# Alignment distances with context rows on the partitions, and one transfer per lane and direction

**Profile.** The page is one execution under the profiler, slowest core; times in us unless marked ns, Lnnn a source line. Parts: engine busy times, 40 slices in busy tenths (PEclk is TensorE's granted clock), DMA queues, the critical chain, the costliest instruction groups (busy, mean ns, idle before and its releaser), DMA issues.

```text
span 343.5 us, 5533 instructions; the slowest of 8 cores (339.4 to 343.5 us)
## 1 busy us (share of the span) xinstructions
PE 234.2 (68%) x1805; PEld 188.8 (55%) x1805; DVE 217.2 (63%) x1125; ACT 98.2 (29%) x288; POOL 26.7 (8%) x67
## 2 busy tenths in 40 slices
PE   5999999999999998889960000000260569899972
PEld 4856668899899776685840000000250239799751
DVE  0376753545343676464476999999999887553554
ACT  0467840522211778433333000000000001231660
POOL 2000001000003520101102000000000000002500
PEclk9999999999999999999995555555585557999997
DMA  7998999400005900000000000000100000000000
GB/s 171 293 325 271 294 319 310 103 0 2 0 2 158 309 26 0 3 2 0 3 2 10 17 7 1 1 0 2 27 16 0 0 1 2 0 2 1 1 2 8
DMA packets 11999, 23.09 MB, mean 67 GB/s; under 512 B 3385, under 2 KB 5569, under 8 KB 11586
## 3 DMA queue, kind: packets, MB, share of 16 engines
q1 hardware_dynamic: 11970, 22.73, 22.3%
HBM read 22.04 MB, written 0.07 MB: 64 GB/s over the span
## 4 chain that ended last, share of the span: by engine, by line
PE 49%; DVE 33%; issue 8%; ACT 4%; DMA 2%; POOL 2%; SPq 0%; POOLq 0%; DVEq 0%; ACTq 0%
PE bank L293 7%; PE bank L688 7%; DVE arena L1203 7%; DVE best L1199 6%; PE bank L353 6%; DVE best L1193 5%; PE bank L674 4%; PE bank L369 4%; DVE arena L1374 3%; PE bank L565 3%; PE bank L1466 2%; PE bank L391 2%; ACT probs L446 2%; PE bank L1477 2%; DMA arena<-w_wk 2%
## 5 line engine op out<-in xcount | busy, mean ns | idle before, releaser
L293 PE MATMUL bank<-ident 128*128 128x128 f32 x332 | 47.8, 303 | 72.0 <-DVE arena L1203 69.9
L293 PEld LDWEIGHTS bank<-ident 128*128 128x128 f32 x332 | 44.9, 215 | 73.4 <-issue 70.3
L353 PE MATMUL bank<-work 128*128 128x256 f32 (+1 forms) x160 | 31.8, 391 | 0.0
L1193 DVE TENSOR_TENSOR best<-arena 64x16 f32<-64x16 f32 x158 | 26.7, 169 | 7.9 <-DMA arena<-arena 2.1
L688 PE MATMUL bank<-xnT,arena 128*128 128x256 f32 x128 | 29.2, 381 | 0.6 <-DVE work L755 0.6
L1203 DVE TENSOR_TENSOR_SCAN arena<-best,arena 64x17 f32<-64x17 f32 x158 | 29.2, 185 | 0.1
L446 ACT ACTIVATE probs<-logit,nmx 128x256 f32<-128x256 f32 x48 | 24.0, 501 | 16.6 <-DVE nmx L487 16.6
L286 POOL TENSOR_TENSOR rstd<-ve,neghalf 128x2 f32<-128x2 f32 (+1 forms) x8 | 5.2, 646 | 273.0 <-DVE ve L277 273.0
L353 PEld LDWEIGHTS bank<-work 128*128 128x128 f32 (+1 forms) x160 | 23.0, 188 | 5.8 <-issue 2.9
L688 PEld LDWEIGHTS bank<-xnT,arena 128*128 128x128 f32 x128 | 23.7, 190 | 4.0 <-DVE work L755 1.0
L369 PE MATMUL bank<-ident,probs 128*128 128x128 f32 x160 | 22.6, 278 | 3.4 <-ACT probsT L456 1.7
(11 more groups left out here) (290 smaller groups left out, 398.3 us busy)
## 6 DMA issues: line engine op xcount, KB each, us to landing
arena<-w_g SPq DMA_DIRECT2D x1, 2176.0 KB, 13.9
arena<-w_u SPq DMA_DIRECT2D x1, 2176.0 KB, 19.0
arena<-w_d SPq DMA_DIRECT2D x1, 2176.0 KB, 23.7
arena<-w_w SPq DMA_DIRECT2D x1, 2048.0 KB, 18.3
arena<-w_gate SPq DMA_DIRECT2D x1, 1792.0 KB, 14.0
arena<-w_up SPq DMA_DIRECT2D x1, 1792.0 KB, 18.6
arena<-w_wk SPq DMA_DIRECT2D x1, 512.0 KB, 5.9
arena<-w_wq SPq DMA_DIRECT2D x1, 512.0 KB, 8.5
```

The source lines that it names most:

```text
L293: pe.matmul(bk[:, 0:P], ident[:, :], ident[:, :], start=True, stop=True)
L353: last = pe.matmul(scores_at[u % 4][:, n * S:(n + 1) * S], qh, kh, start=True, stop=True)
L1193: dve.tensor_tensor(best[:, s % 2, 1:BW], cost3[:, s, 1:BW], cost3[:, s, 0:W], ALU.min).then_inc(sm_["best_ready"], 1)
```

**Timings so far.**

| what | value |
|---|---|
| time, median of 3 runs (range) | 345.59 us (345.31 to 345.61) |
| span of the profiled execution, slowest core | 343.5 us |
| granted clock, median of die 0 and die 1 | 0.844 and 0.845 |
| VectorE busy | 217.2 us (63% of the span) |
| TensorE busy | 234.2 us (68%) |
| ScalarE busy | 98.2 us (29%) |
| GpSimd busy | 26.7 us (8%) |
| DMA packets | 11999 |
| in the chain that ended last, the sweep's lines L1203, L1199 and L1193 | 7%, 6%, 5% of the span |

**Task.**

```python
def _pairwise_euclidean(a, b):          # a: context rows, b: layernorm(x) rows
    aa = jnp.sum(a * a, axis=-1)[:, None]
    bb = jnp.sum(b * b, axis=-1)[None, :]
    return jnp.sqrt(jnp.maximum(aa + bb - 2.0 * (a @ b.T), 0.0))
...
# cost of the warping
r = d_ij + jnp.minimum(jnp.minimum(up, left), diag)
...
x = x + _L2_xattn_ref(ctx_1024, _layernorm(x, axis=-1))
```

**Patch.** Distances are computed with the 128 context rows of a direction on the partitions and the 256 tokens on the columns, both directions side by side. The row norms become a per-partition scalar (`aa`), the token norms are added by a product with ones, -2 is folded into a copy of the context (`m2c`). VectorE refines the first direction and GpSimd the reversed one. Each lane and direction has a transfer of its own, which collects 16 columns from 128 partitions into one partition; SyncE issues those of the first direction, ScalarE those of the reversed one. The sweep waits for both. Two memsets of `XN2` at the start and two fields of the constant pack go.

```diff
+            for d in range(NDIR):
+                act.mul(m2c[:, d * HR:(d + 1) * HR], CX[:, d * S:d * S + HR], -2.0).then_inc(sm_["m2c_ready"], 1)
...
         def dist_pe(pe):
-            ln_pe(pe, 4, bT[1], 13, 2)
...
-            for c in range(W):
-                for r, half, d in quarters:
...
-                    last = pe.matmul(bS[c // 8][r:r + LANES, (c % 8) * DQ:(c % 8 + 1) * DQ],
-                                     XN2[:, o:o + (LANES - 1) * W + 1:W], CX[:, i:i + DQ], start=True, stop=True)
...
+            for t in range(nt):
+                pe.wait_ge(sm_["xn_ready"], sum(LN_TILES[:4]) + t + 1)
+                v = xn[:, t * D:(t + 1) * D]
+                pe.transpose((bLN, bY)[t][:, 0:P], v, ident[:, :]).then_inc(sm_["xnT_full"], 1)
+                pe.transpose(bO[t][:, 0:P], v, ident[:, :]).then_inc(sm_["xnT_again"], 1)
...
+            for t in range(nt):
+                lo, hi = t * P, (t + 1) * P
+                pe.wait_ge(sm_["xf_ready"], t + 1)
+                for d in range(NDIR):
+                    pe.matmul(bS[d][:, lo:hi], m2c[:, d * HR:(d + 1) * HR], xnT[:, lo:hi], start=True, stop=False)
+                pe.wait_ge(sm_["sqx_ready"], t + 1)
+                for d in range(NDIR):
+                    last = pe.matmul(bS[d][:, lo:hi], ones[:, 0:P], sqx[:, lo:hi], start=False, stop=True)
+                    if t == nt - 1:
+                        last.then_inc(sm_["d_full"], 1)
...
+                act.activation(sqx[:, t * P:(t + 1) * P], bO[t][:, 0:P],
+                               ACT.Square).then_inc(sm_["sqx_ready"], 1)
+            for d in range(NDIR):
+                act.wait_ge(sm_["d_pos"], d + 1)
+                act.activation(dinv[:, d * S:(d + 1) * S], d2[:, d * S:(d + 1) * S], ACT.Ln,
                                bias=tiny[:, :]).then_inc(sm_["d_ln"], 1)
...
+                dve.tensor_scalar(d2[:, d * S:(d + 1) * S], src[:, ::-1] if d else src, aa[:, d:d + 1], 0.0,
+                                  ALU.add, ALU.max).then_inc(sm_["d_pos"], 1)
...
+        def refine_pool(pool, link):
+
+            a, y, t = (v[:, S:2 * S] for v in (d2, dinv, dtmp))
+            pool.wait_ge(sm_["d_inv"], 2)
+            link(pool.tensor_tensor(t, a, y, ALU.mult))
+            link(pool.tensor_tensor(a, t, y, ALU.mult))
+            link(pool.tensor_scalar(a, a, -0.5, 1.5, ALU.mult, ALU.add))
+            pool.tensor_tensor(dnat[:, S:2 * S], a, t, ALU.mult).then_inc(sm_["turned_done"], 1)
...
-        def skew(eng):
+        def skew(eng, d):
 
             eng.wait_ge(sm_["dpad_set"], 1)
-            eng.wait_ge(sm_["d_done"], NDC + 1)
+            eng.wait_ge(sm_["turned_done" if d else "d_done"], 1)
             for n, (lo, hi) in enumerate(SKEW):
                 for k in range(lo, hi):
-                    eng.dma_start(dskew[k:Q:LANES, LAG * k * BW:(LAG * k + DQ) * BW], dnat[k:Q:LANES, :]) \
-                        .then_inc(sm_[f"skew{n}"], 16)
-            for k in range(K):
-                eng.dma_start(dskew[k:Q:LANES, (LAG * k + DQ) * BW:(LAG * k + HR) * BW], dnat[Q + k:2 * Q:LANES, :]) \
-                    .then_inc(sm_["lower"], 16)
+                    lane = d * LANES + k
+                    rows = v3(dskew, BW)[lane:lane + 1, LAG * k:LAG * k + HR, 1:BW]
+                    eng.dma_start(rows, dnat[:, d * S + k * W:d * S + (k + 1) * W]).then_inc(sm_[f"skew{n}"], 16)
...
-                        dve.wait_ge(sm_[f"skew{n}"], 16 * (hi - lo))
-                if s == DQ:
-                    dve.wait_ge(sm_["lower"], 16 * K)
+                        dve.wait_ge(sm_[f"skew{n}"], 16 * NDIR * (hi - lo))
...
-            skew(sp)
+            skew(sp, 0)
...
             dist_act(act)
+            skew(act, 1)
             l3_context_act(act)
```

More of the change, by code:

```diff
@@ L59 @@
 for _n, _w in (("flag", 2), ("dpad", BW), ("final", K), ("turn", K), ("lane_j", W), ("label", RW),
-               ("eye", NSEG), ("conv", 2), ("row_j", S), ("to_lane", T * NDIR * LANES), ("column", NDIR * W)):
+               ("eye", NSEG), ("conv", 2), ("row_j", S)):
     PACK[_n] = (PACKED, PACKED + _w)
@@ L131, in build @@
         at[:] = N0, N0 + N1
-        dnat = take(HR // 2 * BW)
         seg = take(K * SEGW)[0:Q]
@@ L143, in build @@
         jrow_at = take(SR)[0:Q]
-        XN2 = sb("XN2", [P, NDIR * 2 * S])
         sqc = sb("sqc", [P, NDIR * S])
-        norms = sb("norms", [P, T * NDIR * W])
-        aaq = sb("aaq", [P, HR // 2])
+        sqx = sb("sqx", [P, S])
+        m2c = sb("m2c", [P, NDIR * HR])
+        aa = sb("aa", [P, NDIR])
+        dnat = sb("dnat", [P, NDIR * S])
         best = sb("best", [Q, 2, BW])
@@ L204, in build @@
             f2_logit f2_exp f2_coef f2_cT f2_cTc f2_up f2_hidA f2_hidD f2_down f2_acc f2_y
-            half_ready bias3_ready x_out f2_diff sqc_ready aa_full xf_ready sqx_ready norms_ready bb_full
-            d_full d_pos d_ln d_inv d_done best_ready
-            tables_set pads_set dpad_set lower
+            half_ready bias3_ready x_out f2_diff xnT_again sqc_ready m2c_ready aa_full xf_ready sqx_ready
+            d_full d_pos d_ln d_inv d_done turned_done best_ready
+            tables_set pads_set dpad_set
             forward seg_in seg_last span_ready seg_full looked on_ready on_turned
@@ L261, in build @@
         LN_TILES = [T] * 5 + [1] * 3
+        XNT4 = 5
         def ln_dve(dve, link, n):
@@ L303, in ln_act_copy @@
         def ln_act_copy(act, n):
-            act.wait_ge(sm_["xnT_full"], n + 1)
+            act.wait_ge(sm_["xnT_full"], n + 1 if n < 4 else n + T)
             cols = LN_TILES[n] * P
@@ L1044, in f1_dve @@
             add_y(dve, link).then_inc(sm_["x_done"], 1)
[L1053 to L1059, removed]
+        d2, dinv = probsT[:, :, :].rearrange("p a b -> p (a b)"), logit[:, :, :].rearrange("p a b -> p (a b)")
+        dtmp = cx[:, 0:NDIR * S]
         cost3 = cost.rearrange("p (s c) -> p s c", c=BW)
         seg4 = seg.rearrange("p (k t c) -> p k t c", t=SR + 1, c=BW)
-        quarters = [(32 * (2 * half + d), half, d) for half in range(2) for d in range(NDIR)]
         def small_act(act):
@@ L1070, in small_act @@
             act.activation(sqc[:, :], CX[:, :], ACT.Square).then_inc(sm_["sqc_ready"], 1)
+            for d in range(NDIR):
+                act.mul(m2c[:, d * HR:(d + 1) * HR], CX[:, d * S:d * S + HR], -2.0).then_inc(sm_["m2c_ready"], 1)
         def small_pe(pe):
             pe.wait_ge(sm_["sqc_ready"], 1)
-            for r, half, d in quarters:
-                o = d * S + half * DQ
-                last = pe.matmul(bY[r:r + LANES, 0:DQ], ones[:, 0:LANES], sqc[:, o:o + DQ], start=True, stop=True)
+            for d in range(NDIR):
+                last = pe.matmul(bY[:, d:d + 1], sqc[:, d * S:d * S + HR], ones[:, 0:1], start=True, stop=True)
             last.then_inc(sm_["aa_full"], 1)
@@ L1081, in small_dve @@
             dve.wait_ge(sm_["aa_full"], 1)
-            link(dve.tensor_copy(aaq[:, :], bY[:, 0:DQ]))
+            link(dve.tensor_copy(aa[:, :], bY[:, 0:NDIR]))
         def dist_pe(pe):
-            ln_pe(pe, 4, bT[1], 13, 2)
[L1087 to L1094, removed]
-            for c in range(W):
-                for r, half, d in quarters:
-                    o = d * 2 * S + c
-                    i = d * S + half * DQ
-                    last = pe.matmul(bS[c // 8][r:r + LANES, (c % 8) * DQ:(c % 8 + 1) * DQ],
-                                     XN2[:, o:o + (LANES - 1) * W + 1:W], CX[:, i:i + DQ], start=True, stop=True)
-                if c % 8 == 7:
-                    last.then_inc(sm_["d_full"], 1)
+            nt = LN_TILES[4]
+            keep_warm(pe, bT[1], 13)
+            for t in range(nt):
[3 more added lines that the diff above has]
+                pe.transpose(bO[t][:, 0:P], v, ident[:, :]).then_inc(sm_["xnT_again"], 1)
+            keep_warm(pe, bT[1], 2)
+            pe.wait_ge(sm_["m2c_ready"], NDIR)
+            for t in range(nt):
[8 more added lines that the diff above has]
+                        last.then_inc(sm_["d_full"], 1)
         def dist_act(act):
@@ L1107, in dist_act @@
             for t in range(T):
[L1108 to L1113, removed]
+                act.wait_ge(sm_["xnT_again"], t + 1)
+                act.activation(sqx[:, t * P:(t + 1) * P], bO[t][:, 0:P],
+                               ACT.Square).then_inc(sm_["sqx_ready"], 1)
+            for d in range(NDIR):
+                act.wait_ge(sm_["d_pos"], d + 1)
+                act.activation(dinv[:, d * S:(d + 1) * S], d2[:, d * S:(d + 1) * S], ACT.Ln,
                                bias=tiny[:, :]).then_inc(sm_["d_ln"], 1)
-            for k in range(NDC):
-                y = dinv[:, k * DCW:(k + 1) * DCW]
-                act.wait_ge(sm_["d_ln"], k + 1)
+            for d in range(NDIR):
+                y = dinv[:, d * S:(d + 1) * S]
+                act.wait_ge(sm_["d_ln"], d + 1)
                 act.activation(y, y, ACT.Exp, scale=-0.5).then_inc(sm_["d_inv"], 1)
@@ L1122, in dist_dve @@
```

(32 more changed lines are left out.)

**Predicted.** It took the serial chain before the sweep, then the sweep's gapless 158 steps, as the bound. A first step about 4.5 us earlier, less 0.3 us of stalls, gave 4.2 us net: 341.4 us, 8 in 10 between 340.2 and 344.4.

**After the run.** Run time went up by 2.9%.

The kernel became slower: 355.65 us (median of 5 runs) against 345.59 us before, a ratio of 1.0288 with a 95% interval of 1.0271 to 1.0304, so about 10 us. Four of the five runs took 354.53 to 356.62 us; the fifth, 373.6, had two cores at a lower clock and is left out of the ratio. The profiled execution has a span of 353.2 us.

The account below looks back on a forecast made before the run.

Parts of the forecast that it names:

- the stretch between the last normalised tile and the first step of the sweep is serial: Before the sweep: one serial chain of 13.3 us, from which nearly every microsecond saved comes off the end.
- The step that failed: Transfers into the table: one from 128 partitions landed in 1.6 us, so many pieces alone should not hurt much.
- the 0.3 us allowed for stalls: In the sweep: 0.3 us of stalls given back, because the waits cover groups of lanes.
- The row of 0.54 us each: Transfer issue: 0.54 us each; two queues in parallel keep 0.54 us a lane against the sweep's 0.85.
- The rival in the prediction: Transfers into the sweep: small pieces cause a 6.5 us stall at step 22, giving 347.6 us; slower overall had 0.08.
- The 1.05: The rival's transfer pace: 1.05 us a lane, so lane 15 lands 15.8 us after lane 0.
- 4.5 us up to the first step and 4.2 net: Tile to sweep: first step at 180.0 to 180.2, about 4.5 us earlier; net 4.2 us less.
- the finished products: After the last tile: transposes, copies and squares, and eight products of 128 columns, allowed 1.8 us.
- add, max, Ln and Exp: After the products: VectorE's add and max at 0.42 us; ScalarE's Ln, Ln, Exp, Exp at 0.5 each.
- GpSimd's four operations: Refining the reversed direction: four operations at 0.5 to 0.65 us, from near 175.5 to near 177.9.
- ScalarE's issuing: Reversed direction's transfers: issuing them delays only ScalarE work that is needed after the sweep.

**Why the prediction was wrong.**

The prediction was 341.4 us, faster; 355.65 us was measured. It was right that the stretch between the last normalised tile and the first step of the sweep is serial, that what is saved there comes off the end unless it is given back, and that small pieces were the strongest danger. The direction was wrong.

**The main cause.** The distances now reach the table in 32 transfers of 128 pieces of 64 bytes, issued from two queues at once and written to partitions next to one another and 32 apart. They are taken in more slowly than they are issued: one every 0.68 us against one every 0.33. The sweep waits 16.3 us for transfers, in four waits, where it waited 2.1 us before. With as many pieces of the same size written over 128 partitions of a buffer that nobody reads (and at multiples of 64 bytes) the waits fell to 4.1 us and the kernel took 0.9953 of the time of before (0.9936 to 0.997); with the lanes' partitions 4 and the directions 64 apart, and the pieces 68 bytes apart as in the kernel after but in such a buffer too, the stretch from the last tile to the end of the sweep took 78.7 us instead of 90.4. With the lanes' own partitions in such a buffer, and even with aligned pieces, it took 85.8, so at least 7.1 us come from which partitions the transfers go to. The Trainium skill, SBUF — State Buffer, Door 1: The DMA port swizzle, says that the DMA side of SBUF has 16 ports, that four neighbouring partitions and those 32 further on share one, and that partitions 4 or 64 apart do not. The run with partitions 4 and 64 apart agrees (landing after 3.0 us instead of 11.6); as it changed both distances at once, it doesn't show each by itself.

**The step that failed** is the one that read "a transfer from 128 partitions landed in 1.6 us, so the many pieces alone should not hurt much", and with it the 0.3 us allowed for stalls. That row was one transfer alone, of 512-byte pieces, each to its own place in the output tensor and not in SBUF. It says nothing of 128 pieces into one partition, and nothing of a stream of such transfers. The row of 0.54 us each was for issue; the pace of a stream is set by the slower of issue and intake. Issue stayed near (0.65 us a queue, so 0.33 for the two); intake took 0.68 us a transfer, and so the median landing grew to 11.6 us although the fastest took 2.3.

**The rival in the prediction** (small pieces pace the transfers at 1.05 us a lane, 347.6 us) had the right kind of mechanism and was given too small a chance and too small a price. The 1.05 had no row behind it, and the kernel after took 2 x 0.68 = 1.4 us a lane. The rival had the pieces cost the same wherever they go and only the lane pace suffer, and it counted on the first step being on time. In fact the first step also came late: it needs only one transfer of each direction, but the first reversed one was issued at 180.5 us behind two of the first direction and held the step until 185.8, 5.3 us later. The wait ahead of the first step alone was 6.5 us (3.0 with spread destinations).

**The gain was over-sized too.** It was put at 4.5 us up to the first step and 4.2 net. With spread destinations, where transfers landed 1.8 us after issue, the stretch from the last tile to the first step shrank by 13.36 - 9.68 = 3.7 us, and with the sweep included by 80.57 - 77.95 = 2.6 us. Terms, read in the kernel after: from the last tile to the finished products 2.6 us (allowed 1.8); add, max, Ln and Exp 2.0 us more (allowed 2.4), so that they end 4.65 us after the tile (allowed 4.2); GpSimd's four operations 180.42 - 177.48 = 2.9 us (allowed 2.4; its products took 0.72 to 0.78 us each instead of 0.51). Stalls of the sweep 68.27 - 67.20 = 1.1 us (allowed 0.3). A slower issue fits with it: each queue issues a transfer every 0.65 us (from 180.5 to 190.3 for 15) instead of every 0.54. Step 12 of the sweep needs the 11th transfer of each queue, which is then issued 6.5 us after the first instead of 5.4, while 12 steps take 5.1. The whole kernel gained 1.6 us of 346.6 (the ratio of 0.9953) rather than 2.6. In that run's trace the last tile came later (169.7 to 173.7 us over the cores, against 168.3 to 171.3 before), and why stays open.

**What was right**: half of the pieces (64 a transfer) took the loss away entirely (344.35 us), and pieces of 512 bytes into the same partitions did too (ratio 0.9963, 0.9941 to 0.9985), so neither the new layout of the distances by itself nor the split of the refinement between VectorE and GpSimd is what made the kernel slower. ScalarE's issuing was off the path, as forecast: from the sweep to the end 90.9 us against 91.5.

What stays open: what exactly neighbouring partitions share, and how much of the loss the 32 between the directions and the 1 between the lanes cause separately. Of the 12.5 us between the kernel after and the one with spread destinations, 4.6 went when the pieces were aligned to 64 bytes in a buffer that nobody reads; whether the stride of 68 bytes or the table that the sweep reads accounts for them was not tried.

**What to carry to other kernels.**

For a stream of small transfers, ask for the pace at which their destination takes them in, not only for the issue time and the landing time of one; one row of a lone transfer, even of 128 pieces, says nothing of it. When many transfers are in flight at once, try destinations that are not neighbours (here 4 and 64 partitions apart), and pieces as long as the layout allows; a layout that saves 3 to 4 us of computation but turns 4 KB rows into 64-byte pieces can lose 12 to the copying. And compare the pace of the pieces with what the destination takes in; the loss is not in proportion to their number: with half of them the loss here was gone, not halved.

**What the runs showed of the hardware.**

- The cost of a small piece depends on where it lands. The 4608 packets of the skewed copy took 40.5% and 36.7% of 16 engines' time over 27 us when they met in the lanes' partitions, and 5.2% each when spread (and aligned to 64 bytes). With partitions 4 and 64 apart instead of 1 and 32, 128 unaligned pieces a transfer landed after 3.0 us instead of 11.6.
- Large pieces keep up in the same place: 16 pieces of 512 bytes a transfer, the same 8 KB into the same partitions at the same pace, landed after 2.0 and 2.1 us. The Trainium skill, SBUF — State Buffer, Door 1: The DMA port swizzle, gives 27.6 GB/s measured for the four partitions of one port; by that page 8 KB would take an estimated 0.3 us, just under the 0.33 us between two transfers here. With 512-byte pieces the traces agree with it; with 64-byte pieces they don't.
- The Trainium skill, DMA: Bandwidth & Descriptors, Why small descriptors are slow (HBM only), says that transfers within SBUF don't suffer from small pieces. The run with spread destinations agrees (1.8 us to landing), the kernel after does not (11.2 and 11.7), and there the measurement decides.
- VectorE and GpSimd instructions with two SBUF inputs each both took longer while the two engines worked side by side. VectorE's scalar_tensor_tensor on 128x256 took 0.96 and 0.83 us beside GpSimd's work, while the same operation on twice the columns took 0.69 us alone in the kernel before:

```profile
178.42 0.69 DVE L1144 SCALAR_TENSOR_TENSOR probsT<-work,logit 128x512 f32<-128x512 f32 x1
```

  GpSimd's 0.72 to 0.78 us compare with a mean of 0.51 for its 128x256 products before. The Trainium skill, SBUF — State Buffer, Who interferes with whom, says that a VectorE operation with two SBUF inputs and a GpSimd operation that reads SBUF exclude one another for whole instructions; the durations agree, but no run here took one of them away, so the cause isn't shown.
